# Spreading a top-k search over the phases of a cross-attention kernel, with a deeper context ring

### What is the reference?

```python
x = x + xattn(layernorm(x), ctx, Wq, Wk, Wv, Wo)   # 16 heads, 4 key/value heads of 96
    # keys and values of concat(ctx, latents): 822 rows; softmax; output product with Wo
x = x + lora_ffn(layernorm(x), W, b, A, B, gate_w, gate_b)
x = x + crucial(layernorm(x), ctx, conv_w, gamma, beta)
    # top_k(ctx values, 60) per (batch, feature) -> mask; masked max and mean,
    # a 7-tap convolution, batch norm, sigmoid; gates the masked and unmasked features
x = x + routed_lora(layernorm(x), A, B, Wr, br)
```

### Which lines change?

The 64 pairs of the whole top-k search become one list of 320 levels. 40 of them run in the query phase (`QUERY_LEVELS`), 25 in the first stage, 33 or 32 in each of the next seven and 25 in the last one (`LEVELS_IN`). The stages with both parts put none into slots 0 to 2 and 33 to 36; the short sort that opened each batch's search at a seam is done once. The ring of context tiles has five buffers instead of four. SyncE issues loads in the order of the slots, each search pair after the level that ends its predecessor in the ring. GpSimd no longer loads the second pair and stores the masks as pairs end. Buffers are rearranged to make room, and the flag on ties is formed at slot 24 of the last stage instead of slot 0. The counts of levels, the arithmetic of each level and the products are the same.

```diff
+CR, TR = 5, 3
+PAIRS = NB * J // 2
...
-        (c32, t32), _ = row(region_ct, ("c32", [P, 4, NC], F32), ("t32", [P, 6, NC], F32))
+        (c32, t32), _ = row(region_ct, ("c32", [P, CR, NC], F32), ("t32", [P, 2 * TR, NC], F32))
...
-        BATCH_STEPS = SORT_STEPS + J // 2 * PAIR_STEPS - SORT_STEPS
-
-        def pair_done(p):
-
-            return min(SORT_STEPS + (p + 1) * PAIR_STEPS, BATCH_STEPS)
+        SEARCHED = PAIRS * PAIR_STEPS
+
+        def pair_done(q):
+
+            return min(SORT_STEPS + (q + 1) * PAIR_STEPS, SEARCHED)
...
-        def level_counts():
-
-            room = []
-            for k in range(LAST):
-                r = k % SC
-                if k < SLOTS:
-                    taken = 1.2 * (r in PEAK_AT) + 0.6 * (r in (4, 6)) + 1.1 * (k in K_SLOT) + 0.6 * (k in V_SLOT)
-                    room.append(4.4 - taken)
-                else:
-                    room.append(2.4 if k < LAST - 2 else 0)
-            got, counts, total = 0, [], 0.0
-            for left in room:
-                total += left
-                now = round(len(LEVELS) * J // 2 * total / sum(room))
+        def spread_levels(total, room):
+
+            got, counts, left = 0, [], 0.0
+            for part in room:
+                left += part
+                now = round(total * left / sum(room))
                 counts.append(now - got)
                 got = now
             return counts
 
-        LEVEL_COUNTS = level_counts()
+        def room_at(b, at, k):
+
+            r = k % SC
+            taken = 1.1 * (k in K_SLOT) + 0.6 * (k in V_SLOT)
+            if at is None:
+                return (3.2 if k < SLOTS else 2.1) - taken - (k >= SLOTS - SC and r in PEAK_AT) if 5 <= k < 33 else 0
+            taken += 1.0 * (r in PEAK_AT) + 0.6 * (r in (4, 6))
+            if b is None:
+                return 3.8 - taken if k < 24 else 0
+            return (5.0 - taken if k < SLOTS else 2.1 - taken) if 3 <= k < 33 else 0
+
+        LEVELS_IN = (25,) + (33,) * 6 + (32, 25)
+        QUERY_LEVELS = (4,) * 9 + (2, 1, 1)
+        COUNTS = [spread_levels(n, [max(room_at(f if f < NB else None, f - 1 if f else None, k), 0) for k in range(LAST)])
+                  for f, n in enumerate(LEVELS_IN)]
+        assert sum(LEVELS_IN) + sum(QUERY_LEVELS) == PAIRS * len(LEVELS)
+
+        def pairs_done(f, k):
+
+            before = sum(QUERY_LEVELS[:k]) if f is None else sum(QUERY_LEVELS) + sum(LEVELS_IN[:f]) + sum(COUNTS[f][:k])
+            now = before + (QUERY_LEVELS[k] if f is None else COUNTS[f][k])
+            return range(before // len(LEVELS), now // len(LEVELS))
...
+            def load_c(n):
+                if n < NB * J:
+                    if n >= CR:
+                        sp.wait_ge(c_lo, n - CR + 1)
+                    sp.dma_start(c32[:, n % CR, :], a["ctx"][n // J, n % J]).then_inc(c_loaded[n % CR], 16)
+
+            def load_t(q):
+
+                if q < PAIRS:
+                    if q >= TR:
+                        sp.wait_ge(topk_step, pair_done(q - TR))
+                    b, p = divmod(q, J // 2)
+                    sp.dma_start(t32[:, 2 * (q % TR):2 * (q % TR) + 2, :],
+                                 a["ctx"][b:b + 1, 2 * p:2 * p + 2].rearrange("o j p s -> p (o j) s"))\
+                        .then_inc(t_loaded[q % TR], 16)
+
+            def load_next_pairs(f, k):
+                for q in pairs_done(f, k):
+                    load_t(q + TR)
...
             def query_moves(i):
                 for par in range(2):
+                    if i > 0:
+                        load_next_pairs(None, 2 * i + par - 1)
                     sp.wait_ge(w_lo, 2 * i + par + 1)
                     load_block(a["wq"], 2 * i + 2 + par, par)
...
-            def loads(b, odd, more=True):
-                for j in range(4, J):
-                    sp.wait_ge(*lo_part(b, j - 4))
-                    sp.sem_inc(sp_passed, 1)
-                    load_c(b, j)
-                    if j == 5 and (not isinstance(b, int) or b > 0):
-                        sp.wait_ge(topk_step, (b - 1) * BATCH_STEPS + pair_done(6))
-                        sp.sem_inc(sp_passed, 1)
-                        load_t(b, 0)
-                if more:
-                    for j in range(4):
-                        sp.wait_ge(*lo_part(b, J - 4 + j))
-                        sp.sem_inc(sp_passed, 1)
-                        load_c(b + 1, j)
-                buffers_free(b)
-                for p in range(3, J // 2):
-                    sp.wait_ge(topk_step, b * BATCH_STEPS + pair_done(p - 3))
-                    sp.sem_inc(sp_passed, 1)
-                    load_t(b, p)
-                    if p - 3 < KB:
-                        move_keys(b, odd, p - 3)
-                    if p - 3 == KB - 1:
+            def loads(b, at, odd):
+
+                for j in range(J if at is None else 0):
+                    load_c(b * J + j + CR)
+                for k in range(LAST):
+                    if at is not None and k in LATE_C:
+                        for j in LATE_C[k]:
+                            load_c(b * J + j + CR)
+                    load_next_pairs(b, k)
+                    if k == K_SLOT[0]:
+                        buffers_free(b)
+                    if k in K_SLOT:
+                        move_keys(b, odd, K_SLOT.index(k))
+                    if k == K_SLOT[-1]:
                         load_queries(b, odd)
-                if more:
-                    sp.wait_ge(topk_step, b * BATCH_STEPS + pair_done(5))
-                    sp.sem_inc(sp_passed, 1)
-                    load_t(b + 1, 2)
-
-                    sp.wait_ge(acc_done, ACC2 + b * PER_B + KB + 4)
-                    sp.sem_inc(sp_passed, 1)
-                    load_latents(b + 1)
-
-            loads(0, 0)
-            loads(1, 1)
-            for i in range(1, NB // 2 - 1):
-                loads(2 * i, 0)
-                loads(2 * i + 1, 1)
-            loads(NB - 2, 0)
-            loads(NB - 1, 1, False)
+                    if k == V_SLOT[3] and b < NB - 1:
+                        sp.wait_ge(acc_done, ACC2 + b * PER_B + KB + 4)
+                        load_latents(b + 1)
+                    if k in EARLY_C and b < NB - 1:
+                        for j in EARLY_C[k]:
+                            load_c((b + 1) * J + j + CR)
+
+            for b in range(NB):
+                loads(b, b - 1 if b else None, b % 2)
...
+            for k in range(SLOTS):
+                load_next_pairs(NB, k)
+                for m in range(2, J):
+                    if k == max(out_slot(m - 2, 0) - 1, 0):
+                        stream(a["wo"], N_O, QB, m, m % 2, 2)
+                if k == 26:
+                    sp.wait_ge(flag_kept, 1)
+                    sp.dma_start(x[:, J - 1, :], a["x"][:, J - 1, :]).then_inc(x_again, 16)
+                if k == 12:
+                    sp.dma_start(x[:, 0:J - 1, NH_TOK:NT], a["x"][:, 0:J - 1, NH_TOK:NT]).then_inc(x_last, 16)
                     load_attended(oT, 1, NB // 2, NB - 1)
...
+            def store_masks(f, k):
+
+                for q in pairs_done(f, k):
+                    if q % 2:
+                        b, h = divmod(q // 2, J // 4)
+                        pool.wait_ge(topk_step, pair_done(q))
+                        pool.dma_start(m_dram[:, h * 4:h * 4 + 4, b:b + 1, :].rearrange("p j b t -> p (j b) t"),
+                                       m_stage[:, h % 2, :, :]).then_inc(m_stored[h % 2], 16)
...
-            def pair_loaded(b, p):
-                if p == 1 and (not isinstance(b, int) or b > 0):
-                    dve.wait_ge(t_second, b * 16)
-                else:
-                    dve.wait_ge(t_loaded[p % 3], (b * (3, 2, 2)[p % 3] + p // 3 + 1) * 16)
-                dve.sem_inc(dve_passed, 1)
...
+            def pair_loaded(q):
+                dve.wait_ge(t_loaded[q % TR], (q // TR + 1) * 16)
...
+                    if p == J // 2 - 1:
+                        settle(q // (J // 2))
...
+            todo = [(q, k) for q in range(PAIRS) for k in range(len(LEVELS))]
+
+            def search(count):
+
+                for _ in range(count):
+                    level(*todo.pop(0))
+
+            def query_lo(m, par):
+                dve.wait_ge(acc_hi, m + 1)
+                split_lo(two(q_stage[:, par, 1, :]), acc[:, 2 * par:2 * par + 2, 0:NH_TOK],
+                         two(q_stage[:, par, 0, :]), 1.0 / WS).then_inc(acc_evac, 1)
+
+            weight_lo(1, 1, 1)
+            query_lo(0, 0)
+            sort_first()
+            search(QUERY_LEVELS[0])
+            weight_lo(2, 0, 1)
+            query_lo(1, 1)
+            search(QUERY_LEVELS[1])
+            for m in range(2, QB - 2):
+                weight_lo(m + 1, 1 - m % 2, 1)
+                query_lo(m, m % 2)
+                search(QUERY_LEVELS[m])
+            weight_lo(QB - 1, 1, 1)
+            for c in range(J // 2):
+                if c == 3:
+                    query_lo(QB - 2, 0)
```

(159 more changed lines are left out.)

70 lines of the change are left out of this document (32 added, 38 removed).

### Where does the old version spend its time?

One profiled execution on the slowest core, in us unless ns is written; L12 is line 12 of the kernel. 1 busy time (PEld: TensorE's weight loads), 2 busy tenths in 40 slices (PEclk: granted clock), 3 DMA queues, 4 the chain that ended last, 5 costly groups with the idle time before them and its releaser, 6 DMA issues.

```text
span 2576.9 us, 33975 instructions
## 1 busy us (share of the span) xinstructions
PE 2080.2 (81%) x11770; PEld 1196.9 (46%) x11770; DVE 1819.8 (71%) x4258; ACT 711.1 (28%) x1451; POOL 834.8 (32%) x637
## 2 busy tenths in 40 slices
PE   1599798898998989989899798998948999900057
PEld 1255454454554555545455454554524555600033
DVE  6811499889899898998999987434683222287984
ACT  2211312223232232232322322332321111055720
POOL 6500122325243252342522522222251011174550
PEclk9799899999999999999999999998958999855558
DMA  5042543325233243242513322533400111200002
GB/s 211 13 184 88 175 134 111 108 63 143 69 92 108 71 137 78 70 125 66 142 58 72 118 74 84 194 126 100 150 2 27 72 59 55 87 0 0 1 0 102
DMA packets 136389, 229.89 MB, mean 89 GB/s; under 512 B 69250, under 2 KB 90242, under 8 KB 131458
## 3 DMA queue, kind: packets, MB, share of 16 engines
q1 hardware_dynamic: 130644, 214.86, 27.0%
q0 software_dynamic: 5616, 13.37, 2.0%
HBM read 191.89 MB, written 26.21 MB: 85 GB/s over the span
## 4 chain that ended last, share of the span: by engine, by line
PE 53%; DVE 33%; issue 6%; ACT 3%; DMA 2%; POOL 1%; DVEq 1%; ACTq 0%; SPq 0%; POOLq 0%
PE acc L1028 17%; DVE over L1489 9%; PE acc L1082 9%; PE acc L1183 8%; PE acc L1069 7%; DVE passed L1493 4%; PE pvo L1156 3%; PE stp L1141 3%; DVE y L1396 3%; DVE acc_q L1369 3%; DVE least L1496 1%; DVE best L1450 1%; PE sco L1121 1%; DVE work L1452 1%; DVE head_max L1543 1%
## 5 line engine op out<-in xcount | busy, mean ns | idle before, releaser
L1028 PE MATMUL acc<-y,w 128*128 128x400 f16 x2784 | 507.1, 345 | 61.7 <-DVE y L1396 55.6
L1489 DVE TENSOR_SCALAR_CACHE_REDUCE over<-t,best 128x622 f16<-128x622 f32 x640 | 521.8, 852 | 1.6
L1069 PE MATMUL acc<-c,wkv 128*128 128x411 f16 x2304 | 443.3, 346 | 16.5 <-DMA c<-latent_split 14.4
L621 POOL TENSOR_TENSOR p<-p,p 128x400 f16<-128x400 f32 (+1 forms) x224 | 212.2, 947 | 736.9 <-ACT p L828 725.8
L1028 PEld LDWEIGHTS acc<-y,w 128*128 128x128 f16 x2784 | 276.3, 100 | 289.6 <-DVE y L1396 63.1
L1082 PE MATMUL acc<-wkv,c 128*128 128x384 f16 (+1 forms) x1920 | 337.7, 327 | 0.0
L1069 PEld LDWEIGHTS acc<-c,wkv 128*128 128x128 f16 x2304 | 227.0, 100 | 207.0 <-issue 37.7
L826 ACT ACTIVATE p<-stp 128x400 f32<-128x400 f32 (+1 forms) x224 | 112.6, 503 | 680.5 <-PE stp L1141 677.7
L614 POOL TENSOR_TENSOR c<-c,c 128x722 f16<-128x722 f32 x128 | 195.5, 1555 | 277.4 <-ACT c L819 277.2
L585 POOL TENSOR_TENSOR acc_s<-acc_s,x 128x800 f32<-128x800 f32 x64 | 137.1, 2142 | 421.6 <-DVE x L1701 270.9
L1082 PEld LDWEIGHTS acc<-wkv,c 128*128 128x128 f16 (+1 forms) x1920 | 186.0, 100 | 125.9 <-issue 13.9
(11 more groups left out here) (196 smaller groups left out, 2740.3 us busy)
## 6 DMA issues: line engine op xcount, KB each, us to landing
c<-ctx SPq DMA_DIRECT2D x128, 361.0 KB, 3.6
t<-ctx SPq DMA_DIRECT2D x57, 722.0 KB, 4.5
w_a<-wo SPq DMA_DIRECT2D x32, 768.0 KB, 4.4
w<-w SPq DMA_DIRECT2D x16, 1024.0 KB, 4.8
w<-wq SPq DMA_DIRECT2D x12, 1024.0 KB, 5.2
x<-x SPq DMA_DIRECT2D x5, 1600.0 KB, 11.1
latent_split<-y SPq DMA_DIRECT2D x2, 3200.0 KB, 14.3
c<-latent_split SPq DMA_DIRECT2D x16, 400.0 KB, 5.3
```

Of the source, the lines that this page charges most:

```text
L621: nc.gpsimd.tensor_tensor(p16[0:w, k % 4, 1, :], p32[0:w, k % 2, :], p16[0:w, k % 4, 0, :], ALU.subtract).then_inc(plo_done, 1)
L1028: mm = nc.tensor.matmul(acc[0:rows, bank + h, 0:NH_TOK], wb[:, l, j, :], rhs[:, r, j, half(h)], start=(j == 0 and l == 0 and r == 0), stop ...
L1069: mm = nc.tensor.matmul(acc[:, K_BANK[m] + h, 0:SH], wkv[:, l, j, m * P:(m + 1) * P], c16[:, r, j, half(h, SH)], start=(j == 0 and l == 0 ...
L1489: nc.vector.tensor_scalar(over[:, side, :], t32[:, 2 * (p % 3) + side, NQ:NC], lst[:, side, probe:probe + 1], None, ALU.is_gt, ALU.add, ac ...
```

### What were the times without the change?

| | |
|---|---|
| time, median of 3 runs | 2585.39 us (2580.5 to 2589.05) |
| the profiled execution | 2578.73 us, span 2576.9 us |
| TensorE (PE) busy | 2080.2 us, 81% |
| VectorE (DVE) busy | 1819.8 us, 71% |
| ScalarE (ACT) busy | 711.1 us, 28% |
| GpSimd (POOL) busy | 834.8 us, 32% |
| mean granted TensorE clock | 0.901 |

### What was predicted before the run?

The prediction took TensorE to be nearly full in the seven stages but for seam waits on VectorE's score peaks. Stages -70, first stage -14, query phase +5 and last attention +3 gave -76 us: 2508 us, range 2472 to 2548.

### What happened to the run time?

The edit saved 2.6% of the run time.

The changed kernel took 2515.38 us (median, 2514.47 to 2523.77), the one before 2585.45 us: a ratio of 0.9737 (95% interval 0.9711 to 0.9764). The profiled execution took 2515.55 us with a span of 2513.7 us, 63.2 us under the profiled span of before. The medians differ by 70 us; what follows accounts for the 63 us of the two traces.

What follows compares the result with a forecast made beforehand.

Steps and rivals of the forecast that it cites:

- The seam: Seven stages with both parts: GpSimd holds a two-column search operation, delaying score peaks; 10 us a stage gained, 70 in all.
- The ceiling of 13 us a stage: Stages with both parts: a full TensorE needs 151 us for 895 matmuls, not 164, so at most 13 us gained each.
- Tiles as the next wait: Stages with both parts: context tiles can become the next wait, so 10 us a stage expected instead of 13.
- The first stage: Stage with VectorE busy 124 of 132 us: fifteen levels fewer free VectorE, loads and tile arrival stay; 14 us gained.
- The query phase: Query blocks of 16.2 us: four added levels (11 to 12.4 us) barely fit, except in the first block; 5 us lost.
- The last attention: Final phase, 55 us of VectorE work in 160: 25 levels add about 70 us there; delayed peaks cost perhaps 3 us.
- The sum: Whole kernel: -70 - 14 + 5 + 3 = -76 us, forecast as 2508 us.

### Why was the prediction right, and where a step of it was not?

The forecast was 2508 us (2472 to 2548) and faster; measured were 2515.38 us against 2585.45 us.

**What made it faster.** Of 63 us between the two traces, the seven stages that form keys and values of one batch while they attend with the batch before gave 53.5 us (1151.5 to 1098.0 us). TensorE had waited there for VectorE, 64.8 us in all for the peaks of the scores at the seams between stages: an operation of the top-k search on two columns stood ahead of a peak in VectorE's list and was held up there by GpSimd, by up to 11.7 us. The main gain is that this wait is gone. It takes two parts of the change. With 33 levels of the search a stage instead of 40 but levels still at the seams, the seven stages took 1118.0 us. These 33.5 us belong to the fewer levels together with the opening sort and a search pair's load that left the seam, the ring of five and the new order of loads. Two of these were sized: with 36 or 37 levels a stage in place of 32 or 33 the changed kernel's seven stages took 17.5 us more (1115.5 us), with a ring of four 2.8 us more. Keeping the seams free of levels on top gave the other 20 us. Free seams with 40 levels a stage gave nothing (1155.8 us for the seven, 2590.31 us for the kernel): the waits came back in other slots. Of the 53.5 us, 41.9 us were idle time of TensorE; 11.7 us came from its busy time, for the same matmuls at a mean granted clock of 0.99 instead of 0.97 (from 781 to 787 us of the kernel before, right behind a seam's wait, it was 0.66). The first stage gave 16.4 us: with 40 levels VectorE made TensorE wait there 7.4 us for peaks and 2.5 us for values, with 25 levels not at all.

**The seam.** The forecast took 10 us a stage from the seam, and explained the late peaks by one search operation on two columns, 11.69 us long, which it took to be held up by GpSimd. The mechanism was right; its size was not. The gain was 7.6 us a stage (53.5 / 7), with 2.9 of it from the free seams. A part of the error is a reading: the 72.3 us of waits for peaks behind "about 10 us a stage" hold 7.4 us of the first stage, and the seven have 64.8 us, 9.3 a stage.

That the hold delays the peaks is shown twice. With GpSimd writing zeros instead of subtracting the context, in the kernel before, the seven stages fell from 1151.5 to 1120.4 us, and the wait for peaks from 64.8 to 43.0 us. And with 33 levels and the seams filled, five stages had search operations held for 5 to 14 us and waited 7.8 to 11.7 us for a peak, while two with as many levels at the seam and none held over 1.5 us waited 0.6 us or not at all, and took 152.5 and 150.0 us.

What the forecast left out is a second wait under the first. In the run with zeros, 32.2 us of VectorE's time at the seams (4.0 to 5.1 us at each) was a wait for the load of a batch's second search pair, which GpSimd issued there; it lies in the 43.0 us that TensorE still waited. In the kernel before it showed at one seam only (5.6 us). The change did away with it too: SyncE issues that load in the order of the slots, and VectorE waited for no search pair in the seven stages. What this is worth by itself was not run.

In the kernel before, the search's small operations took up to 11.70 us beside GpSimd's subtractions; in the run with zeros, those beside fills alone took 0.19 us at most, and those beside the subtractions that were left up to 1.32 us. A section of the Trainium skill bears on it, "SBUF — State Buffer", "Who interferes with whom": a VectorE instruction with two inputs in SBUF contends with a GpSimd instruction that reads SBUF, and not with one that only writes it. These traces agree with that rule: 11.70 us beside subtractions, 0.19 us at most beside fills.

**The ceiling of 13 us a stage.** By the rate of a full TensorE the forecast held a stage to gain at most 13 us (164 to 151 us). Over the seven stages that bound held: 53.5 us of 91. The last of them took 149.8 us, a little less than the 151, and the first 153.3 us; the five between took 157 to 160 us. These fell short by waits of two kinds: 24.7 us for the normalised outputs, behind search levels in VectorE's late slots, which did not change when GpSimd's hold was taken away, and about 11 us that did (2502.54 us for that kernel, 1087.1 us for its seven stages). The first kind is the price of the free seams: with the seams filled it was 0.2 us.

**Tiles as the next wait.** This did not happen. TensorE never waited for a context tile at a seam, and with the ring cut back to four the seven stages took 1100.8 us instead of 1098.0.

**The first stage.** Forecast 14 us, measured 16.4 us. TensorE was busy for all of its 109.7 us.

**The query phase.** The forecast feared a crowded VectorE in the first block and among the key and value weights, and its price was right (5 us forecast, 5.6 us measured) mostly by luck. Four levels fit into a block: TensorE did 357 matmuls in 60 us (356 before), and was done with the queries as early. The loss is in the first load of latents, for which TensorE waited 20.7 us instead of 14.4: SyncE issues it behind the load of a search pair, which waits for a level behind the last query block. Without levels in the query phase the changed kernel issued it at 310.93 us and not at 314.77, and started the keys at 317.9 us as before. The profile shows this in the kernel after (SyncE's issues):

```profile
311.45 0.38 SPq L421 DMA_DIRECT2D q_split<-q_stage  x1
...
314.28 0.38 SPq L404 DMA_DIRECT2D t<-ctx  x1
314.77 4.13 SPq L455 DMA_DIRECT2D c<-latent_split  x2
```

It pays all the same: without levels in the query phase the kernel took 2552.52 us, 37 us more, by a first stage of 135.5 us (10.5 us of it a wait for the load of the queries, which stood behind that of a search pair) and seven stages of 1115.5 us.

**The last attention.** Forecast +3 us, measured +1.7 us, with VectorE's busy time up from 59 to 121 us of it.

**The sum.** Forecast -70 - 14 + 5 + 3 = -76 us; the traces have -53.5 - 16.4 + 5.6 + 1.7 = -62.6 us. (2585.39 - 76 is 2509; the forecast said 2508.) The term that was sized wrong is the seven stages, 70 us forecast and 53.5 us measured. What stays open is how the 33.5 us divide among their parts: with a ring of four the kernel took 2524.55 us, with an interval that overlaps that of the change, and neither the order of the loads nor the early load of the second search pair was tried by itself.

### What carries over to other kernels?

An engine that runs side work in order delays what another engine waits for by whatever stands ahead in its list, and a short operation there can become a long one beside another engine's work. Background work therefore wants both fewer pieces per stage and slots away from the critical results: here free seams at 40 levels gave nothing, 33 levels with filled seams (and the new loads) 33.5 us, both together 53.5 us. Free slots at one end crowd the other: 24.7 us of waits for outputs were the price. Look for phases where that engine idles (10 of 60 us busy in the query phase) and move work there first. After a wait is explained, look for one hidden under it: the late load of a search pair showed at one seam of seven before, and at all seven once the held operation was gone. When loads are put in the order of the slots, check what stands behind a load that waits: a query load did, for 10.5 us, in the run without levels in the query phase.

### What did the runs show of the hardware?

A VectorE operation on two columns with both operands in SBUF, 0.16 us by itself, took up to 11.70 us beside GpSimd's subtractions in the kernel before. One began at 767.07 us, and the GpSimd rows of that stretch follow one another without a gap until 778.74 us, when the operation ended:

```profile
768.74 4.58 POOL L614 TENSOR_TENSOR c<-c,c 128x722 f16<-128x722 f32 x3
773.28 0.93 POOL L621 TENSOR_TENSOR p<-p,p 128x400 f16<-128x400 f32 x1
774.18 4.56 POOL L614 TENSOR_TENSOR c<-c,c 128x722 f16<-128x722 f32 x3
```

So an operation can be held through several GpSimd instructions in a row. It need not be: nine us earlier in the same trace, inside another stretch without a gap, two such operations were held for about the length of one subtraction (1.5 us) each.

```profile
758.25 6.10 POOL L614 TENSOR_TENSOR c<-c,c 128x722 f16<-128x722 f32 x4 [10.03 <-ACT c L819]
...
758.48 1.33 DVE L1493 SCALAR_TENSOR_TENSOR passed<-above,least 128x2 f32<-128x2 f32 x1
...
759.85 1.48 DVE L1496 SCALAR_TENSOR_TENSOR least<-passed,least 128x2 f32<-128x2 f32 x1
```

What decides between the two stays open. The count over a probe (`over`, one tensor operand) kept its 0.85 us beside the same subtractions, and a predicated copy of 16 columns, 0.17 us by itself, took 5.43 us in the run with the seams filled again:

```profile
753.64 5.43 DVE L1489 COPY_PREDICATED best<-passed,best 128x16 f32<-128x16 uint32 x1
```
